# A values pass that loads stored row parts and takes its value rows by head through memory

### Which function is being tuned?

```python
x = x + 0.5 * _L0_ffn_ref(_layernorm(x), gate, up, down, topk_idx, topk_weight)
# _L0_attn_ref(_layernorm(x), ...): b, s = 2, 2048; H = 16 heads of HD = 64
v = (x @ wv.T).reshape(b, s, H, HD)                  # q and k likewise, then rotated
scores = jnp.einsum('bshd,bstd->bsht', q, k) / sqrt(HD)
weights = softmax(scores, axis=-1)
attn = jnp.einsum('bsht,bstd->bshd', weights, v).reshape(b, s, HIDDEN)
x = x + attn @ wo.T
x = x + 0.5 * _L0_ffn_ref(_layernorm(x), gate, up, down, topk_idx, topk_weight)
```

### What does the change do?

The scores pass also stores the two parts of each tile's normalized, turned rows, and the values pass loads them in place of the rows, so that it has no normalization, turning and splitting of its own. The value rows are stored in memory by tile and loaded by head, in place of two rounds of transposes and copies. The attention matmuls of the tile before stand ahead of blocks 4 and 5 of the value matmuls (counted from 0); they stood ahead of blocks 6 and 7. The loads of the softmax weights and of the residual's rows keep their place behind the stores.

```diff
             self.attn = dram("attention_weights", (NT, P, HEADS * P))
+            self.x_parts = [nc.dram_tensor(f"attention_x_{part}", (NT, P, D), F32).ap() for part in ("hi", "lo")]
+            self.v_rows = dram("value_rows", (N, D))
...
 # scores pass, SyncE
+                def store_parts(t):
+                    sp.wait_ge(xlo_done, t.n + 1)
+                    for kept, part in zip(self.x_parts, (x_hi, x_lo)):
+                        sp.dma_start(row(kept, t.n), part[t.par][:].rearrange("p k t -> p (k t)").bitcast(F32)).then_inc(x_out[t.par], 16)
+                def tile(t):
+                    load(At(t.n + 1, None, 1 - t.par))
+                    store_parts(t)
...
 # scores pass, ScalarE and VectorE, ahead of writing x_hi and x_lo
+                    if not (isinstance(n, int) and n < 2):
+                        act.wait_ge(x_out[par], half * 32)
...
 # values pass
+            v_tiles = self.v_rows.rearrange("(i p) h -> i p h", p=P)
+            v_heads = self.v_rows.rearrange("(i g t) (h d) -> i (t h) g d", g=HEADS, t=P // HEADS, h=HEADS)
...
 # SyncE
-                def load(n, first=False):
+                def load(t, first=False):
                     if not first:
-                        sp.wait_ge(norm.done, n)
-                    sp.dma_start(xt[:], row(x1_tiles, n)).then_inc(x_in, 16)
+                        sp.wait_ge(v_done, t.n - 1)
+                    for kept, part in zip(self.x_parts, (x_hi, x_lo)):
+                        sp.dma_start(part[t.par][:].rearrange("p k t -> p (k t)").bitcast(F32), row(kept, t.n)).then_inc(x_in[t.par], 16)
...
                 def tile(t, last=False):
                     if not last:
-                        load(t.n + 2)
+                        load(At(t.n + 1, None, 1 - t.par))
                     store(t.n - 1)
                     finish(t.n)
...
 # TensorE: turn_x and the transposes of item are gone
+                def attend(n, b, first=False):
+                    pe.wait_ge(vals_in, n * 16 + 16)
+                    pe.wait_ge(p_in, n * 16 + 16)
                     if not first:
+                        pe.wait_ge(alo_done, n * 2 + (b - 1))
+                    for q in range(8):
+                        g = b * 8 + q
+                        for par in range(2):
+                            mm = nc.tensor.matmul(ps_b[b][par * HD:(par + 1) * HD, q * HD:(q + 1) * HD], vals[:, g, :],
+                                                  prob_t[:, g, :, par::2], start=True, stop=True)
+                    mm.then_inc(a_done, 1)
...
-                    pe.wait_ge(xlo_done, t.n + 1)
+                    pe.wait_ge(x_in[t.par], t.half * 32 + 32)
                     if not first:
                         pe.wait_ge(rows_done, t.n)
                     for s in range(8):
-                        if not first:
-                            item(t.n - 1, s, isinstance(t.n, int) and t.n == 1)
+                        if not first and s in (4, 5):
+                            attend(t.n - 1, s - 4, isinstance(t.n, int) and t.n == 1)
...
-                    if not last:
-                        turn_x(t.n + 1)
                     if not first:
                         project(t.n - 1)
...
 # ScalarE: the copies of vals_t and vals are gone
+                def copy_rows(n):
                     act.wait_ge(v_done, n + 1)
-                    if not first:
-                        act.wait_ge(t_done, n * 4)
                     nc.scalar.copy(rows[:], ps_v[:]).then_inc(rows_done, 1)
+                    act.wait_ge(rows_done, n + 1)
+                    act.dma_start(row(v_tiles, n), rows[:]).then_inc(rows_out, 16)
+                    act.wait_ge(rows_out, n * 16 + 16)
+                    if not (isinstance(n, int) and n == 0):
+                        act.wait_ge(a_done, n * 2)
+                    heads = v_heads[n] if isinstance(n, int) else v_heads[bass.ds(n, 1)].rearrange("o p g d -> (o p) g d")
+                    act.dma_start(vals[:], heads).then_inc(vals_in, 16)
...
 # VectorE: normalize and x_parts are gone from the values pass
```

More of the change, by code:

```diff
@@ L1148, in scores_pass @@
             pt_stored = self.sems(ctx, "s", "pt_stored0", "pt_stored1")
+            x_out = self.sems(ctx, "s", "x_out0", "x_out1")
             x_tiles = self.x1.rearrange("(i p) h -> i p h", p=P)
@@ L1161, in load @@
                     sp.dma_start(xt[t.par][:], row(x_tiles, t.n)).then_inc(x_in[t.par], 16)
+                def store_parts(t):
+                    sp.wait_ge(xlo_done, t.n + 1)
+                    for kept, part in zip(self.x_parts, (x_hi, x_lo)):
+                        sp.dma_start(row(kept, t.n), part[t.par][:].rearrange("p k t -> p (k t)").bitcast(F32)).then_inc(x_out[t.par], 16)
                 load(At.const(0), True)
                 load(At.const(1), True)
-                pairs(sp, 2, NT - 1, load)
+                load(At.const(2))
+                store_parts(At.const(0))
+                store_parts(At.const(1))
+                def tile(t):
+                    load(At(t.n + 1, None, 1 - t.par))
+                    store_parts(t)
+                pairs(sp, 2, NT - 3, tile)
+                tile(At.const(NT - 2))
+                store_parts(At.const(NT - 1))
+                for q in x_out:
+                    sp.wait_ge(q, NT * 16)
             def t_source(b):
@@ L1251, in _, with x_parts @@
             def _(act):
-                def x_parts(n, par):
+                def x_parts(n, par, half=0):
                     act.wait_ge(xt_done, n + 1)
+                    if not (isinstance(n, int) and n < 2):
+                        act.wait_ge(x_out[par], half * 32)
                     nc.scalar.copy(x_hi[par][:], ps_x[:]).then_inc(xhi_done, 1)
@@ L1297, in tile @@
                 def tile(t):
-                    back(t.n - 1, lambda: x_parts(t.n + 1, 1 - t.par))
+                    back(t.n - 1, lambda: x_parts(t.n + 1, 1 - t.par, t.half + t.par))
                 tile(At.const(1))
@@ L1314, in normalize, with x_parts @@
                     norm.vector(dve, t.n, xt[t.par][:], xn[:])
-                def x_parts(n, par):
+                def x_parts(n, par, half=0):
                     dve.wait_ge(xhi_done, n + 1)
+                    if not (isinstance(n, int) and n < 2):
+                        dve.wait_ge(x_out[par], half * 32)
                     nc.vector.tensor_tensor(x_lo[par][:], ps_x[:], x_hi[par][:].bitcast(F32),
@@ L1379, in tile @@
                 def tile(t, first=False, last=False):
-                    x_next = (lambda: None) if last else (lambda: x_parts(t.n + 1, 1 - t.par))
+                    x_next = (lambda: None) if last else (lambda: x_parts(t.n + 1, 1 - t.par, t.half + t.par))
                     if not last:
@@ L1475, in values_pass @@
             self.split_weights("vw", [(w, *p) for w, p in zip((self.wv, self.wo), parts)])
-            xt = sb("xt", [P, D])
             res = sb("res", [P, D])
-            xn = sb("xn", [P, D])
             res_n = sb("res_n", [P, D])
-            norm = Norm(self, ctx, "v_norm")
             norm_2 = Norm(self, ctx, "v_norm_2")
@@ L1484, in values_pass @@
             rows = sb("rows", [P, D])
-            vals_t = sb("vals_t", [HD, P, HEADS])
             vals = sb("vals", [P, HEADS, HD])
@@ L1489, in values_pass @@
             a_lo = sb("a_lo", [P, DB, P], F32R)
-            ps_x = self.ps(ctx, "v_ps_x", [P, DB, P])
             ps_v = self.ps(ctx, "v_ps_v", [P, D])
@@ L1493, in values_pass @@
             ps_b = [self.ps(ctx, f"v_ps_b{b}", [P, BANK]) for b in range(2)]
[L1494 to L1497, removed]
+            (p_in, r_in, x2_stored, xn_stored, v_done, rows_done, rows_out, vals_in, a_done, ahi_done, alo_done,
+             o_done, x2_done) = self.sems(
+                ctx, "v", "p_in", "r_in", "x2_stored", "xn_stored", "v_done", "rows_done", "rows_out", "vals_in",
                 "a_done", "ahi_done", "alo_done", "o_done", "x2_done")
+            x_in = self.sems(ctx, "v", "x_in0", "x_in1")
+            v_tiles = self.v_rows.rearrange("(i p) h -> i p h", p=P)
+            v_heads = self.v_rows.rearrange("(i g t) (h d) -> i (t h) g d", g=HEADS, t=P // HEADS, h=HEADS)
             x1_tiles = self.x1.rearrange("(i p) h -> i p h", p=P)
@@ L1525, in store @@
                     sp.dma_start(row(xn_tiles, n), res_n[:]).then_inc(xn_stored, 16)
-                load(0, True)
-                load(1)
+                load(At.const(0), True)
+                load(At.const(1), True)
                 finish(0, True)
-                load(2)
                 def tile(t, last=False):
                     if not last:
-                        load(t.n + 2)
+                        load(At(t.n + 1, None, 1 - t.par))
                     store(t.n - 1)
                     finish(t.n)
-                pairs(sp, 1, NT - 4, tile)
-                tile(At.const(NT - 3))
-                tile(At.const(NT - 2), last=True)
+                pairs(sp, 1, NT - 2, tile)
```

(31 more changed lines are left out.)

### What did one profiled run look like?

The page is one execution under the profiler, slowest core; times in us unless marked ns, Lnnn a source line. Parts: engine busy times, 40 slices in busy tenths (PEclk is TensorE's granted clock), DMA queues, the critical chain, the costliest instruction groups (busy, mean ns, idle before and its releaser), DMA issues. The chain is left out here.

```text
span 7093.6 us, 118134 instructions
## 1 busy us (share of the span) xinstructions
PE 6740.7 (95%) x32880; PEld 5395.7 (76%) x32881; DVE 4252.1 (60%) x5790; ACT 2327.4 (33%) x3591; POOL 1733.7 (24%) x2033
## 2 busy tenths in 40 slices
PE   5799999999999969999988999979999999999998
PEld 2578888878888858887876777757888888888886
DVE  8676666666676746666654433435655655665654
ACT  5232323222232225555552222222322222232322
POOL 0333333333333300000000000003434333343343
PEclk9899999999999979999999999989999999999999
DMA  8888897888988821111112222256666666667664
GB/s 288 191 176 174 168 193 156 179 173 169 193 176 184 177 80 46 49 47 44 50 64 98 106 103 106 106 136 177 178 172 181 168 173 171 176 176 182 179 179 127
DMA packets 589817, 1041.86 MB, mean 147 GB/s; under 512 B 42161, under 2 KB 444081, under 8 KB 577200
## 3 DMA queue, kind: packets, MB, share of 16 engines
q1 hardware_dynamic: 462464, 663.56, 38.2%
q0 software_dynamic: 108864, 344.03, 18.7%
q10 hardware_dynamic: 18432, 33.56, 1.3%
HBM read 756.83 MB, written 306.71 MB: 150 GB/s over the span
## 5 line engine op out<-in xcount | busy, mean ns | idle before, releaser
L744 POOL DMA_INDIRECT m_xg<-normalized_rows,m_x_at x1080 | 1107.2, 1025 | 474.5 <-issue 227.8
L76 PE MATMUL m_ps_g<-m_w_hi,m_x_hi 128*128 128x512 f32 x2112 | 861.3, 408 | 84.8 <-DVE m_x_lo L981 80.4
L76 PE MATMUL m_ps_o<-m_w_hi,m_m_hi 128*128 128x512 f32 x2112 | 841.9, 399 | 16.9 <-DVE m_m_lo L1018 11.5
L78 PE MATMUL m_ps_o<-m_w_hi,m_m_lo 128*128 128x512 f32 x2112 | 841.2, 398 | 0.0
L77 PE MATMUL m_ps_o<-m_w_lo,m_m_hi 128*128 128x512 f32 x2112 | 840.4, 398 | 0.0
L77 PE MATMUL m_ps_g<-m_w_lo,m_x_hi 128*128 128x512 f32 x2112 | 839.6, 398 | 0.0
L78 PE MATMUL m_ps_g<-m_w_hi,m_x_lo 128*128 128x512 f32 x2112 | 838.7, 397 | 0.0
L78 PE MATMUL m_ps_u<-m_w_hi,m_x_lo 128*128 128x512 f32 x2112 | 837.8, 397 | 0.0
L76 PE MATMUL m_ps_u<-m_w_hi,m_x_hi 128*128 128x512 f32 x2112 | 837.5, 397 | 0.0
L77 PE MATMUL m_ps_u<-m_w_lo,m_x_hi 128*128 128x512 f32 x2112 | 837.0, 396 | 0.0
L887 ACT CAST m_w_hi<-m_turned_gate_down 128x1024 fp32r<-128x1024 f32 x512 | 500.0, 1047 | 810.6 <-PE m_ps_o L78 702.8
(11 more groups left out here) (267 smaller groups left out, 12259.3 us busy)
## 6 DMA issues: line engine op xcount, KB each, us to landing
m_nat_gate_down<-n_L_ffn_gate_weight_dram SPq DMA_DIRECT2D x264, 512.0 KB
m_nat_up<-in_L_ffn_up_weight_dram SPq DMA_DIRECT2D x264, 512.0 KB, 13.7
m_nat_gate_down<-n_L_ffn_down_weight_dram SPq DMA_DIRECT2D x128, 512.0 KB, 15.2
turned_down_weights<-m_turned_gate_down SPq DMA_DIRECT2D x32, 2048.0 KB, 17.4
m_turned_gate_down<-turned_down_weights SPq DMA_DIRECT2D x32, 2048.0 KB, 8.7
attention_weights<-s_prob_t ACTq DMA_DIRECT2D x128, 256.0 KB, 2.1
v_prob_t<-attention_weights SPq DMA_DIRECT2D x32, 1024.0 KB, 5.7
m_xg<-normalized_rows,m_x_at POOLq DMA_INDIRECT x1080
```

What stands on the lines that cost most here:

```text
L76: nc.tensor.matmul(out, x_hi, w_hi, start=start, stop=False)
L78: return nc.tensor.matmul(out, x_lo, w_hi, start=False, stop=stop)
L744: nc.gpsimd.indirect_dma_start(xg[:, t.par, b * 256:(b + 1) * 256], None, self.xn.rearrange("n (a h) -> (n a) h", a=4), bass.IndirectOffse ...
```

### What were the times without the change?

| what | before |
|---|---|
| median of 3 runs | 7098.22 us |
| the profiled execution: its time, its span | 7095.32 us, 7093.6 us |
| granted TensorE clock, mean of the span | 0.979 |
| PE, DVE, ACT busy | 6740.7 (95%), 4252.1 (60%), 2327.4 (33%) us |
| values pass: first and last value matmuls start | 3753.5 us, 4683.5 us |
| TensorE's waits for the softmax weights, 3780 to 4670 us | 21.0 us in 27 waits, longest 2.2 us |

### What happened to the run time?

The edit cost 1.7% of the run time.

The changed kernel takes 7220.69 us (median of 4 runs, 7218.17 to 7222.23) against 7097.84 us: a ratio of 1.0174, 95% interval 1.0160 to 1.0188, or 123 us slower. The profiled execution has a span of 7216.5 us and a mean granted clock of 0.967.

The account below looks back on a forecast made before the run. A values-pass loop through the softmax weights' load bounds each tile: 29.9 - 0.8 + 2.8 = 31.9 us, plus 2 to 3 us of clock. About 4.3 us in 30 tiles, 129 us, less 5, gives 7222 us, range 7140 to 7262.

Parts of the forecast that it names:

- The loop binds, and the removed work is not in it: Values pass: projection through normalization, store, weights' load, attention to next projection takes 29.9 us; only 0.79 us is removed.
- Without the wait: Values pass, weights landing early enough: TensorE's own work is about 24.6 us a tile, the time near 6935 us.
- Two blocks more behind the attention, 2.8 us, less 0.8 us for the transposes of the rows: Values pass, after the weights land: two more value-matmul blocks, eight transposes fewer; 29.9 - 0.8 + 2.8 = 31.9 us a tile.
- The wait costs clock, 2 to 3 us a tile: At the attention, TensorE idles about 7.2 us for the softmax weights; the lower clock afterwards adds 2 to 3 us.
- the sum: Whole values pass: about 4.3 us more in each of 30 tiles, 129 us, less some 5 us of first normalization.
- First normalization, 5 us saved: First normalization: its removal saves some 5 us, once.
- The value rows' way through memory does not bind: Values pass: the value rows' store and load through memory have over 20 us and should not bind.

Follow-up runs that it names:

- both kernels built on the one before: The kernel before, 7097.84 us, and the kernel before with only the softmax weights asked for ahead of the two stores, 7068.54 us.
- all four built on the changed one: Changed kernel, 7220.69 us; softmax weights ahead of stores, 6940.07; attention back ahead of blocks 6 and 7, 7132.04; wait filled with unread matmuls, 7175.31.

### Why was the prediction right?

The main cause of the 123 us: the load of the softmax weights stayed behind the residual, the normalization and the store, so that TensorE, with less work of its own, reached the attention earlier and waited 7.1 us a tile in place of 0.8, and the attention's new place left two more blocks of value matmuls behind that wait, with the clock at its lower level for the first of them. With nothing changed but that load, moved ahead of the stores, the changed kernel took 6940 us in place of 7221. Of the 4.35 us by which a tile grew, 2.87 - 0.79 = 2.08 us are the two blocks less the transposes that are gone behind the wait, and 1.75 us are the clock; the longer wait itself only takes the place of work that was removed or moved.

The loop in three pieces, as means over the tiles between 3850 and 4600 us:

| us | before | after | after, attention two blocks later | after, wait filled |
|---|---|---|---|---|
| projection's end to first attention | 12.61 | 12.88 | 13.07 | 12.99 |
| first attention to projection | 6.06 | 9.97 | 7.10 | 8.22 |
| projection | 11.07 | 11.24 | 11.32 | 11.25 |
| tile | 29.75 | 34.10 | 31.50 | 32.46 |

Point by point:

- *The loop binds, and the removed work is not in it.* It held. From the projection's end to the attention the time moved by 0.3 us, although 32 transposes, their copies and two blocks of value matmuls were gone from this piece. Without the wait the prediction put the time near 6935 us; with the weights loaded early the kernel took 6940 us. A tile of it took 25.05 us, TensorE's own work, where the prediction had 24.6 us.
- *Two blocks more behind the attention, 2.8 us, less 0.8 us for the transposes of the rows.* It held: with the attention put back by two blocks the piece from the first attention to the projection shrank by 9.97 - 7.10 = 2.87 us, and the eight transposes that are gone had taken 0.79 us in a tile of the kernel before.
- *The wait costs clock, 2 to 3 us a tile.* The mechanism held, the size was somewhat large: the sum used about 2.3 us. With the wait filled by matmuls that nobody reads the piece from the first attention to the projection shrank by 1.75 us. With all three terms it comes to 6.06 + 2.87 - 0.79 + 1.75 = 9.89 us of the measured 9.97. The 0.53 that the prediction gave for the clock after an idle time of 4.24 us came from a window that began in that idle time; from the first matmul on it was 0.50. In one tile the first attention took 1.98 us against 1.17, and the granted clock of that stretch was 0.58: 0.50, the lower level (1.2 GHz), from 4112.40 to 4116.90 us, and nearly the full 2.4 GHz behind that. The Trainium skill, page "TensorE: Matmul & The Clock Gate", section "Loop structure matters more than you think", shows a loop of this kind as its bad case: a wait for a DMA in each round lets the clock fall to half, and the matmuls behind it run slow. The rows agree: in all 30 tiles with waits of 6.6 to 7.9 us the first attention took 1.97 or 1.98 us.
- *First normalization, 5 us saved.* Undersized: the first value matmul came 6.8 us earlier, though the pass's first transposes of its weights came 1.9 us later, so 8.7 us were saved there. The first projection came 6.9 us earlier, and that is what the sum needed in place of 5.
- *The value rows' way through memory does not bind.* It held. The store of the rows landed in 2.6 us and the load by head in 4.2 (medians). In one tile the load was asked for at 4126.84 us, so it landed near 4131, and the projection alone ran until about 4134. With the softmax weights loaded early TensorE had no idle time ahead of the attention in the steady tiles, so this way did not hold it there either.
- *Not foreseen:* the matmuls of the pass start 0.234 us apart where they started 0.229 us apart in the kernel before. Over 96 matmuls and 31 tiles that is about 15 us of TensorE's work. In the changed kernel only what stands in the loop counts: 0.17 us of projection a tile, and part of the value matmuls behind the attention. It helped to make up for the clock term that was too large.

The sum was 4.3 us in 30 tiles less 5; measured were 4.2 us in 31 less 7. The clock term was some 0.6 us a tile too large, and smaller terms that the sum did not have made up for it, as the larger gain at the start did for the 31st tile. That the mechanism was right is shown; that the time came within 2 us of the forecast is in part luck.

### What carries over to other kernels?

When an engine that looks busy all the time is relieved of work, look for the nearest wait that it just missed: here 0.8 us a tile showed that a loop through other engines and a load was already as long as TensorE's own work. Work moved ahead of such a wait earns nothing and work moved behind it is paid in full, and a wait that grows can cost clock on top. A load that needs only a free buffer should not stand in a queue behind stores that wait for the end of the tile; in this kernel that order decided between 123 us lost and 128 us won.

### What did the runs show of the hardware?

- *Clock against idle time.* With waits of 6.6 to 7.9 us the first attention took 1.97 or 1.98 us in all 30 tiles. With waits of 3.7 to 5.3 us (attention two blocks later) it ranged from 1.26 to 1.98 us. With waits of 0.9 to 2.2 us (wait filled) it was 1.15 to 1.17 us in 23 of 26 tiles and 1.64 to 1.98 us in three, which had waits of 1.9 to 2.2 us. In one of the middle kind (a wait of 3.72 us) the attention itself was hardly slower, 1.26 us, and the value matmuls behind it ran at the lower level: the next one took 0.80 us, where it takes 0.50 us at the full clock. That was so in all 30 tiles of the middle kind. So the time of the first attention alone does not show whether a wait cost clock. Useless matmuls that kept TensorE at work made the kernel 45 us faster.
- *The distance of matmuls at the full clock.* 128x512 matmuls of the projection start 0.229 us apart in both kernels built on the one before and 0.234 us apart in all four built on the changed one, with or without waits, with granted clock 1.00 in each. The traffic of the moment is not the cause: in the changed kernel the value matmuls between 4119 and 4122 us start 0.235 us apart, and no transfer ran then (DMA 0.00). Operands and instructions are the same; the change takes out buffers, so the tiles may lie at other places in the memories. Whether that is the cause was not tried. The Trainium skill, page "TensorE: Matmul & The Clock Gate", section "Back-to-back issue gap", gives 512 / 2.4 + 2.5 = 216 ns at the full clock and 512 / 1.2 = 427 ns at half for an isolated matmul, and about 131 ns at N=512 for a sustained stream of weight loads and matmuls. The rows agree with the figure for half at the lower level (0.43 us); at the full clock they lie 13 to 18 ns above 216 and far above 131, and for these matmuls the measured distance decides.
- *Loads by head.* 512 KB in pieces of 64 values (256 bytes) landed in a median of 4.2 us, on the queue of ScalarE beside loads of 2.5 MB a tile on SyncE's. The page counts 110,258 packets under 512 bytes after and 42,161 before, and no row shows a wait of the steady tiles for them.
